# A graph-attention layer whose tile loop forms both one-hot matrices on TensorE instead of ScalarE

## Chip, cores and metric

The kernel runs on one NeuronCore of a Trainium2 chip. The metric is device time in microseconds for one execution of the whole program; lower is better. All times of the profile are microseconds (us) unless marked ns.

## What is computed

A four-head graph-attention layer over 12,500 nodes (256 features) and 200,000 edges, then a residual and a layer norm:

```python
feats  = relu(x @ w1 + b1) @ w2 + b2                      # per head, 64 wide
hid    = relu(concat(feats[src], feats[dst], weight) @ a1 + ab1)   # 129 wide
e      = leaky_relu(hid @ a2 + ab2, 0.2)                  # one number for each edge and head
w      = exp(e - max(e))
pooled = segment_sum(w * feats[dst], src) / (segment_sum(w, src) + 1e-10)
out    = layernorm(x + pooled of the four heads side by side)
```

## The kernel before

**Stages.** A first stage sorts the edges by window (a window is 125 nodes that share `src % 100`) and computes, for each node, the two tables that the edges need: `p_table` (the source's part of `hid`, split in three bf16 parts, read a window at a time) and `qf_table` (the destination's part and its features, 776 f32, gathered a row for each edge). A short bulk stage then turns the sorted edges, 13 blocks of 128 tiles, into records. The tile loop follows, and a last stage divides and normalises.

**Tile loop.** 1664 tiles of 128 edges, 8 tiles to a step, 208 steps; three steps are one body of a hardware loop. `step(i, k)` is written once for each engine, and each engine runs its own list in order; semaphores join them. An offset `off` in a call means that this engine works on the step `k + off`.

- TensorE, for each tile `j` of step k: `hidden_src` (L995) multiplies the turned one-hot `onehot_t` (128 edges as columns; rows 0 to 124 say which node of the window is the edge's source, rows 125 to 127 carry the three bf16 parts of the edge weight) with the window's rows, three bf16 parts in two pieces (L1003, six products), and adds the last 258 gathered columns by an f32 product with the identity (L1007). Then `sum_up` (L985) multiplies the straight one-hot `onehot` (edges as rows) with the weighted features of the step two before (L990, f32).
- VectorE adds the gathered rows, takes the four dot products with `a2` (L1596, L1606; the last read of a tile's PSUM frees it, `s_z_free`), runs the running-maximum chain between tiles 0 to 2 of each step, and adds the sums to `acc` (L1655).
- ScalarE scales the gathered features by the edge's weight, four activations for each tile (`weight`, L1191), takes the exponentials, and builds the one-hots.
- GpSimd issues one gather for each tile (L761); SyncE loads the windows.

**The one-hots before.** For half a step (four tiles) of the step that comes next, `onehots` (L1212) takes on ScalarE |row - number| for each tile (L1220), copies the three weight parts (L1222) and clips 1 - distance (L1224) into one of 24 f32 slots of `onehot`. `turn` (L1010) transposes these four tiles by f32 products with the identity into PSUM bank 6 (L1016), and `take_turned` (L1203) copies the bank into `onehot_t` as bf16 (L1209). `turn(0, 1)` stands behind tile 2 of TensorE's step and serves tiles 4 to 7 of it; `turn(1, 0)` stands behind tile 6 and serves tiles 0 to 3 of the next step. On ScalarE `take_turned(1, 0)` stands behind the first tile's scaling. `records` holds four f32 for each edge: the row number, the weight's parts, the mask and the gather index; ScalarE's queue loads it two steps ahead (L1229).

Of the kernel before, what the change touches and what calls it, by code (L numbers as in the profile page):

```python
# [30 lines left out]
def gnn_layer(nc, x, src, dst, weight, W1, b1, W2, b2, A1, ab1, A2, ab2, out):  # L31
# [5 lines left out]
    P = 128  # L37
# [51 lines left out]
    records = nc.dram_tensor("records", (P * NT, 4), F32, kind="Internal").ap()  # L89
# [4 lines left out]
    with ctx:  # L94
# [14 lines left out]
        iota_row = sb("iota_row", [P, WN])  # L109
# [17 lines left out]
        shift_all = sb("shift_all", [P, NSB, H])  # L127
        last_sb = sb("last_sb", [P, W], I32)
        end_prev = sb("end_prev", [1, W], I32)
        win_pack = sb("win_pack", [1, NT // 4], I32)  # L130
# [3 lines left out]
        win_of = onehot[0:1, :, :].rearrange("p t n -> p (t n)").bitcast(I32)[:, 0:NT]  # L134
        row_tmp = onehot_t[0:1, :, :].rearrange("p t n -> p (t n)").bitcast(I32)[:, 0:NT // 4]
        assert NT <= RING * P
# [105 lines left out]
        rec_all = z[:, 0:NT * 4].rearrange("p (t n) -> p t n", n=4)  # L242
# [5 lines left out]
        shift_flat = shift_all[:, :, :].rearrange("p s h -> p (s h)")  # L248
# [39 lines left out]
        s_win_iota = sem("s_win_iota")  # L288
        s_stage = [sem(f"s_stage{n}") for n in range(4)]
        s_field_mm = sem("s_field_mm")  # L290
        s_dst_low = sem("s_dst_low")
        s_field_a = sem("s_field_a")
        s_field_b = sem("s_field_b")
        s_rec_st = sem("s_rec_st")
# [5 lines left out]
        s_passed_c = sem("s_passed_c")  # L300
# [10 lines left out]
        s_bias_part = sem("s_bias_part")  # L311
# [14 lines left out]
        s_row_dist = sem("s_row_dist")  # L326
# [29 lines left out]
        s_c_const = sem("s_c_const")  # L356
# [64 lines left out]
        assert BULK * P == NT  # L421

# [63 lines left out]
        def _(sp):  # L486
# [96 lines left out]
            sp.dma_start(rec[:, 0:SB, :].rearrange("p t n -> p (t n)"), rec_d[:, 0:SB * 4]).then_inc(s_rec[0], 16)  # L583
            sp.wait_ge(s_rec[0], 16)
            sp.sem_inc(s_start, 1)
# [18 lines left out]
            sp.dma_start(shift_rows.rearrange("(a s) h -> a (s h)", a=1), shift_flat[0:1, :]).then_inc(s_c_shifts, 16)  # L604
# [16 lines left out]
        def _(pool):  # L621
# [7 lines left out]
            pool.iota(iota_row[:, :], [[1, WN]], base=1, channel_multiplier=0, allow_small_or_imprecise_dtypes=True).then_inc(s_const, 1)  # L629
# [13 lines left out]
            pool.tensor_scalar(minus_b, ident[:, :], -1.0, None, ALU.mult).then_inc(s_bias_part, 1)  # L643
# [1126 lines left out]
```

## Time and profile before

| what | value |
|---|---|
| median of 3 runs | 4587.56 us (4586.69 to 4587.84) |
| profiled execution, its own time | 4587.18 us |
| its span (first to last instruction) | 4585.4 us |
| busy share of the span | TensorE 90%, VectorE 89%, ScalarE 72%, GpSimd 51% |
| mean granted TensorE clock | 0.977 of full speed |

Sorting and tables end at about 1268 us, the bulk stage at about 1310 us, the tile loop at about 4468 us; the rest is the last stage. Busy shares over the span are means over these stages. Idle time of an engine that is not what the next step waits for costs nothing.

### The profile page before, as it was taken

To read this page: it belongs to the slowest core of one execution; us is meant where nothing else is said; L and a number is where in the kernel's file an instruction comes from. 1 tells how busy PE (TensorE), PEld (TensorE's weight loads), DVE (VectorE), ACT (ScalarE), POOL (GpSimd) and SP (SyncE) were. 2 spreads that over 40 slices of the span, in tenths; PEclk is the share of its full clock that TensorE was granted. 3 is DMA by queue.
4 is the path that set the end of the run, shared out by engine and by line. 5 is a ranking of instruction groups with operands and counts; after the bars stand their busy time and mean duration, and the time that the engine had idled before them with its cause. 6 is when DMAs were issued, how large, how long until landed. Compare 5 with 4: busy or idle time off the path is not lost.

```text
span 4585.4 us, 128801 instructions
## 1 busy us (share of the span) xinstructions
PE 4132.6 (90%) x25516; PEld 2946.2 (64%) x25517; DVE 4094.2 (89%) x21278; ACT 3319.3 (72%) x11283; POOL 2340.7 (51%) x2495
## 2 busy tenths in 40 slices
PE   2599999999889999999999999999999999999990
PEld 1255555555567777777777777777777777777760
DVE  8888888888779999999999999999999999999988
ACT  1244444444468888888888888888888888888875
POOL 5444444444445555555555555555555555555535
PEclk9799999999989999999999999999999999999995
DMA  2144444444477777777777777777777777777757
GB/s 90 42 99 89 104 96 91 102 96 93 99 220 224 228 223 226 222 224 226 225 224 223 225 227 221 225 225 226 226 220 223 227 226 223 223 226 224 218 157 224
DMA packets 266911, 851.78 MB, mean 186 GB/s; under 512 B 107916, under 2 KB 109584, under 8 KB 266861
## 3 DMA queue, kind: packets, MB, share of 16 engines
q0 software_dynamic: 169920, 673.54, 52.8%
q1 hardware_dynamic: 63543, 160.18, 11.7%
q10 hardware_dynamic: 33398, 17.49, 1.5%
q8 instruction: 20, 0.33, 0.0%
q14 instruction: 30, 0.25, 0.0%
HBM read 739.10 MB, written 111.90 MB: 186 GB/s over the span
## 4 chain that ended last, share of the span: by engine, by line
PE 38%; ACT 28%; issue 3%; DVE 2%; DMA 0%; ACTq 0%; POOL 0%; DVEq 0%; SPq 0%; POOLq 0%
ACT z L1191 19%; PE psum L1003 16%; PE psum L1007 9%; PE psum L990 9%; ACT onehot L1220 4%; ACT onehot_t L1209 3%; PE psum L1016 3%; ACT onehot L1224 2%; PE psum L971 1%; DVE z L1727 1%; DVE z L1720 1%; PE psum L1027 0%; ACT onehot L1222 0%; DVE z L1743 0%; DVE z L1738 0%
## 5 line engine op out<-in xcount | busy, mean ns | idle before, releaser
L761 POOL DMA_INDIRECT z<-qf_table,rec x1664 | 1605.9, 965 | 1458.8 <-PE psum L990 1038.6
L1191 ACT ACTIVATE z<-z 128x64 f32<-128x64 f32 x6656 | 1651.1, 335 | 0.0
L1003 PE MATMUL psum<-p_win,onehot_t 128*128 x9984 | 1409.7, 274 | 87.2 <-ACT onehot_t L1209 67.0
L1003 PEld LDWEIGHTS psum<-p_win,onehot_t 128*128 128x128 bf16 x9984 | 966.5, 97 | 541.6 <-issue 213.0
L990 PE MATMUL psum<-z,onehot 128*128 128x260 f32 x3328 | 1031.9, 392 | 3.8 <-DVE acc L1655 3.5
L1007 PE MATMUL psum<-z,ident 128*128 128x258 f32 x3328 | 1002.2, 383 | 0.0
L1606 DVE SCALAR_TENSOR_TENSOR z<-z,a_b 128x129 f32<-128x129 f32 x3328 | 881.4, 289 | 3.7 <-issue 0.2
L1606 DVE SCALAR_TENSOR_TENSOR z<-psum,a_b 128x129 f32<-128x129 f32 x3328 | 827.5, 286 | 0.0
L721 POOL DMA_INDIRECT sorted_rows<-z x300 | 475.0, 1583 | 635.9 <-DVE z L1484 487.3
L1596 DVE TENSOR_TENSOR z<-z,psum 128x258 f32<-128x258 f32 x1664 | 698.0, 419 | 98.5 <-PE psum L1007 97.2
L1655 DVE TENSOR_TENSOR acc<-acc,psum 125x260 f32 x1664 | 701.5, 422 | 26.2 <-PE psum L990 4.1
L990 PEld LDWEIGHTS psum<-z,onehot 128*128 128x128 f32 x3328 | 577.2, 190 | 97.5 <-DVE acc L1655 24.7
L1209 ACT ACTIVATE onehot_t<-psum 128x512 bf16<-128x512 f32 x416 | 243.6, 586 | 444.3 <-PE psum L1016 444.3
L1220 ACT ACTIVATE onehot<-iota_row,rec 128x125 f32<-128x125 f32 x1664 | 525.6, 389 | 19.3 <-PE psum L990 13.4
L1007 PEld LDWEIGHTS psum<-z,ident 128*128 128x128 f32 x3328 | 501.9, 190 | 20.4
L1426 DVE TENSOR_REDUCE z<-psum 125x4 f32<-125x400 f32 x400 | 229.0, 572 | 186.8 <-PE psum L833 182.9
L868 PE MATMUL psum<-acc 128*128 128x500 f32 x800 | 377.4, 593 | 0.0
L1111 ACT ACTIVATE acc<-psum,acc 128x500 f32<-128x500 f32 x200 | 135.6, 678 | 279.5 <-PE psum L868 279.5
L1471 DVE TENSOR_TENSOR acc<-z 125x1280 bf16<-125x1280 bf16 x400 | 327.0, 818 | 1.9 <-issue 1.9
L1133 ACT ACTIVATE acc<-psum 125x516 bf16<-125x516 f32 x300 | 181.6, 605 | 184.1 <-PE psum L896 104.7
L1016 PE MATMUL psum<-ident,onehot 128*128 128x128 f32 x1664 | 261.5, 280 | 55.9 <-ACT onehot L1224 55.9
L1224 ACT ACTIVATE onehot<-onehot,ones_f 128x500 f32<-128x500 f32 x416 | 298.1, 717 | 0.0
(230 smaller groups left out, 4602.9 us busy)
## 6 DMA issues: line engine op xcount, KB each, us to landing
p_table<-acc SPq DMA_DIRECT2D x100, 338.6 KB
p_win<-p_table SPq DMA_DIRECT2D x100, 338.6 KB
z<-qf_table,rec POOLq DMA_INDIRECT x1664, 4.5
qf_table<-acc SPq DMA_DIRECT2D x75, 339.5 KB
acc<-in_x_dram SPq DMA_DIRECT2D x25, 448.0 KB
z<-in_x_dram SPq DMA_DIRECT2D x20, 560.0 KB
out_dram<-z ACTq DMA_DIRECT2D x20, 560.0 KB
qf_table<-z SPq DMA_DIRECT2D x25, 339.5 KB
```

Source lines behind the costliest of these rows:

```text
L721: pool.indirect_dma_start(out=sorted_rows, out_offset=bass.IndirectOffsetOnAxis(ap=row_i[0:KB[k], (b - 3) % 2, k:k + 1], axis=0), in_=rows ...
L761: pool.indirect_dma_start(out=z_t[:, o + j, :], out_offset=None, in_=qf_table, in_offset=bass.IndirectOffsetOnAxis(ap=rec[:, o + j, 3:4].b ...
L990: pe.matmul(psum[:, 4 + j % 2, 0:H * HF], onehot[:, slot, :], z_t[:, slot, ZW:QW], start=True, stop=True)\
L1003: mm = pe.matmul(to, onehot_t[:, j, :], p_flat[:, bass.ds((w % 2) * (3 * ZW) + (part * ZW + o), n)], start=(part == 0), stop=(part == 2 an ...
L1007: mm = pe.matmul(z_two(slot), ident[:, :], z_t[:, slot, NA:ZW], start=False, stop=True, skip_group_check=True)
L1016: mm = pe.transpose(psum[:, 6, j * P:(j + 1) * P], onehot[:, ((k + off) * SB + u * HALF_SB + j) % RING, :], ident[:, :])
L1191: op = act.activation(z_t[:, slot, o:o + DO], z_t[:, slot, o:o + DO], ACT.Copy, scale=z_t[:, slot, o + DO:o + HF])
L1220: op = act.activation(onehot[:, oo + j, 0:WN], iota_row[:, :], ACT.Abs, scale=-1.0, bias=rec[:, oo + j, 0:1])
L1224: act.activation(onehot[:, oo:oo + HALF_SB, 0:WN], onehot[:, oo:oo + HALF_SB, 0:WN], ACT.Relu, scale=-1.0, bias=ones_f[:, 0:1]).then_inc(s ...
L1596: dve.tensor_tensor(own, own, z_one(slot), ALU.add).then_inc(s_z_added, 1)
L1606: return dve.scalar_tensor_tensor(out=own, in0=of, scalar=0.0, in1=a2_b[:, h * AT:(h + 1) * AT], op0=ALU.max, op1=ALU.mult, accum_out=e_ra ...
L1655: dve.tensor_tensor(a, a, psum[0:WN, 4 + j % 2, 0:H * HF], ALU.add).then_inc(s_acc, 1)
```

## The change

Both one-hots become a clipped product: for an edge with row r and a node number c, 1 - (r - c)^2 = 2rc - r^2 + 1 - c^2 is 1 where r = c and at most 0 elsewhere. Two operands of five bf16 rows hold it: `edge_k` (r, the two bf16 parts of r^2, and two rows of ones; one tile is 128 columns) and `node_k` (2c, -1, -1, and the two parts of 1 - c^2).

- `turn` is now one product with `node_k` as weights and four tiles of `edge_k` moving (512 columns); `take_turned` clips it at 0 into rows 0 to 124, and a small transfer from `row_feats` brings rows 125 to 127, on ScalarE's queue (`s_edge_w`).
- New `rows_of`: four products, each with one tile of `edge_k` as weights and `node_k` moving (128 columns), into the same bank 6; `onehots` is one clip of that bank. The straight one-hots are made for the step before the last (second half, at the start of the step) and for the last step (first half, in its middle), into 12 slots instead of 24.
- On ScalarE `take_turned(1, 0)` moves behind the second tile's scaling. The new `load_edges` loads `edge_k` one step ahead. `records` shrinks to two f32. The new waits on TensorE: `sum_up` on `s_onehot`, `hidden_src` on `s_edge_w`, `turn` on `s_edge_k` and on the clip that empties bank 6.
- Bulk stage: TensorE transposes three fields instead of six; ScalarE and GpSimd write six rows for each tile (row, its square in two parts, three weight parts) into `row_feats`. A few constants, semaphores and table rows move.

```diff
-    records = nc.dram_tensor("records", (P * NT, 4), F32, kind="Internal").ap()
+    records = nc.dram_tensor("records", (P * NT, 2), F32, kind="Internal").ap()
+    row_feats = nc.dram_tensor("row_feats", (NT, 6, P), BF16, kind="Internal").ap()
...
-        iota_row = sb("iota_row", [P, WN])
...
-        onehot = sb("onehot", [P, RING, P])
+        OH = 3 * HALF_SB
+        onehot = sb("onehot", [P, OH, P])
         onehot_t = sb("onehot_t", [P, SB, P], BF16)
-        rec = sb("rec", [P, RING, 4])
+        rec = sb("rec", [P, RING, 2])
...
+        rows_k = sb("rows_k", [P, SPB * SB * P // 2 + P // 2])
...
+        K0, KR = 32, 5
+        edge_k = rows_k[K0:K0 + KR, 0:SPB * SB * P // 2].bitcast(BF16).rearrange("p (s t n) -> p s t n", s=SPB, t=SB)
+        node_k = rows_k[K0:K0 + KR, SPB * SB * P // 2:].bitcast(BF16)
...
+        def onehot_slot(k, j):
+            return (k * 2 + j // HALF_SB) % 3 * HALF_SB + j % HALF_SB
...
-                sp.wait_ge(s_field_a, g + 1)
+                sp.wait_ge(s_field_a, 2 * g + 2)
+                sp.dma_start(rec_d[:, g * P * 2:(g + 1) * P * 2], rec_all[:, g * P:(g + 1) * P, :].rearrange("p t n -> p (t n)")).then_inc(s_rec_st, 16)
                 sp.wait_ge(s_field_b, g + 1)
-                sp.dma_start(rec_d[:, g * P * 4:(g + 1) * P * 4], rec_all[:, g * P:(g + 1) * P, :].rearrange("p t n -> p (t n)")).then_inc(s_rec_st, 16)
+                sp.wait_ge(s_square, 3 * g + 3)
+                sp.dma_start(row_feats[g * P:(g + 1) * P, :, :], plane[:, g % 2, :, :]).then_inc(s_plane_st[g % 2], 16)
...
+            sp.wait_ge(s_const, 26)
+            sp.dma_start(node_k[:, :], node_rows[0:1, :, :]).then_inc(s_const, 16)
+            for n in range(2):
+                sp.wait_ge(s_plane_st[n], 16 * ((BULK + 1 - n) // 2))
...
+            pool.iota(r[:, 0, :], [[1, P]], base=1, channel_multiplier=0, allow_small_or_imprecise_dtypes=True).then_inc(s_const, 1)
+            pool.memset(q[:, 1:3, :], -1.0)
...
+            pool.tensor_scalar(q[:, 0, :], r[:, 0, :], 2.0, None, ALU.mult)
...
+            pool.tensor_scalar(r[:, 2, :], r[:, 1, :], -1.0, 1.0, ALU.mult, ALU.add).then_inc(s_const, 1)
...
+            for g in range(BULK):
+                row = stage[:, g % 4, :].rearrange("p (s f) -> p f s", f=NF)[:, 0, :]
+                sq = square[:, g % 2, :]
+                pool.wait_ge(s_stage[g % 4], g // 4 * 16 + 16)
+                since(pool, s_plane_st[g % 2], g // 2 * 16)
+                pool.tensor_tensor(sq, row, row, ALU.mult).then_inc(s_square, 1)
+                pool.wait_ge(s_square, 3 * g + 1)
+                pool.tensor_copy(plane[:, g % 2, 1, :], sq).then_inc(s_square, 1)
+                pool.wait_ge(s_square, 3 * g + 2)
+                pool.tensor_tensor(plane[:, g % 2, 2, :], sq, plane[:, g % 2, 1, :], ALU.subtract).then_inc(s_square, 1)
...
-                for f in range(NF):
-                    mm = pe.matmul(psum[:, g % 2 * 6 + f // 3, f % 3 * P:(f % 3 + 1) * P],
+                since(pe, s_field_a, 2 * g - 2)
+                for f in range(3):
+                    mm = pe.matmul(psum[:, g % 2 * 6, f * P:(f + 1) * P],
...
+                    if j % HALF_SB == 0:
+                        pe.wait_ge(s_onehot, (i * SPB + (k + off)) * 2 + j // HALF_SB + 1)
...
-                    pe.matmul(psum[:, 4 + j % 2, 0:H * HF], onehot[:, slot, :], z_t[:, slot, ZW:QW], start=True, stop=True)\
+                    pe.matmul(psum[:, 4 + j % 2, 0:H * HF], onehot[:, onehot_slot(k + off, j), :], z_t[:, slot, ZW:QW], start=True, stop=True)\
...
+                        pe.wait_ge(s_edge_w[j // HALF_SB], (i * SPB + k) * 16 + 16)
...
-                    group = (i * SPB + (k + off)) * 2 + u
-                    pe.wait_ge(s_onehot, group + 1)
-                    since(pe, s_oht, group)
+                    group, kn = (i * SPB + (k + off)) * 2 + u, (k + off) % SPB
+                    if u == 0:
+                        pe.wait_ge(s_edge_k[kn], i * 16 + ((k + off) // SPB + 1) * 16)
+                    since(pe, s_onehot, group - 3)
+                    pe.matmul(psum[0:WN, 6, 0:HALF_SB * P], node_k[:, 0:WN], edge_k[:, kn, u * HALF_SB:(u + 1) * HALF_SB, :].rearrange("p t n -> p (t n)"),
+                              start=True, stop=True).then_inc(s_oht_mm, 1)
+                def rows_of(off, u):
+                    group, kn = (i * SPB + (k + off)) * 2 + u, (k + off) % SPB
+                    if live(i, k, off + 1 + u):
+                        pe.wait_ge(s_oht, group + 4)
+                    else:
+                        pe.wait_ge(s_onehot, group)
                     for j in range(HALF_SB):
-                        mm = pe.transpose(psum[:, 6, j * P:(j + 1) * P], onehot[:, ((k + off) * SB + u * HALF_SB + j) % RING, :], ident[:, :])
-                    mm.then_inc(s_oht_mm, 1)
+                        mm = pe.matmul(psum[:, 6, j * P:(j + 1) * P], edge_k[:, kn, u * HALF_SB + j, :], node_k[:, :], start=True, stop=True)
+                    mm.then_inc(s_oh_mm, 1)
...
+                    if j == 0 and live(i, k, -2):
+                        rows_of(-2, 1)
                     if j == SB // 4 and live(i, k, 0):
                         turn(0, 1)
+                    if j == SB // 2 and live(i, k, -1):
+                        rows_of(-1, 0)
...
-                act.wait_ge(s_field_mm, g + 1)
-                act.activation(rec_all[:, g * P:(g + 1) * P, 1:3].bitcast(BF16)[:, :, 0:3],
-                               psum[:, g % 2 * 6 + 1, 0:3 * P].rearrange("p (f t) -> p t f", f=3), ACT.Copy).then_inc(s_field_b, 1)
+                act.wait_ge(s_stage[g % 4], g // 4 * 16 + 16)
+                since(act, s_plane_st[g % 2], g // 2 * 16)
+                of = stage[:, g % 4, :].rearrange("p (s f) -> p f s", f=NF)
+                act.activation(plane[:, g % 2, 0, :], of[:, 0, :], ACT.Copy)
+                act.activation(plane[:, g % 2, 3:6, :], of[:, 3:6, :], ACT.Copy).then_inc(s_field_b, 1)
...
-                    act.wait_ge(s_oht_mm, group + 1)
                     if live(i, k, off - 1):
                         act.wait_ge(s_z_mm, tile(off - 1, u * HALF_SB + HALF_SB - 1) + 2)
-                    act.activation(onehot_t[:, u * HALF_SB:(u + 1) * HALF_SB, :].rearrange("p t n -> p (t n)"),
-                                   psum[:, 6, 0:HALF_SB * P], ACT.Copy).then_inc(s_oht, 1)
+                    first = (i * SPB + (k + off)) * SB + u * HALF_SB
+                    act.dma_start(onehot_t[WN:P, u * HALF_SB:(u + 1) * HALF_SB, :],
+                                  row_feats[bass.ds(first, HALF_SB), 3:6, :].rearrange("t f n -> f t n")).then_inc(s_edge_w[u], 16)
+                    act.wait_ge(s_oht_mm, group + 1)
+                    act.activation(onehot_t[0:WN, u * HALF_SB:(u + 1) * HALF_SB, :].rearrange("p t n -> p (t n)"),
+                                   psum[0:WN, 6, 0:HALF_SB * P], ACT.Relu).then_inc(s_oht, 1)
                 def onehots(off, u):
                     group = (i * SPB + (k + off)) * 2 + u
-                    oo = ((k + off) * SB + u * HALF_SB) % RING
-                    act.wait_ge(s_rec[(k + off) % SPB], i * 16 + ((k + off) // SPB + 1) * 16)
-                    if live(i, k, off - 3):
-                        act.wait_ge(s_agg, tile(off - 3, u * HALF_SB + HALF_SB - 1) + 1)
-                    for j in range(HALF_SB):
-                        op = act.activation(onehot[:, oo + j, 0:WN], iota_row[:, :], ACT.Abs, scale=-1.0, bias=rec[:, oo + j, 0:1])
-                    op.then_inc(s_row_dist, 1)
-                    act.activation(onehot[:, oo:oo + HALF_SB, WN:P], rec_b[:, oo:oo + HALF_SB, 2:5], ACT.Copy)
-                    act.wait_ge(s_row_dist, group + 1)
-                    act.activation(onehot[:, oo:oo + HALF_SB, 0:WN], onehot[:, oo:oo + HALF_SB, 0:WN], ACT.Relu, scale=-1.0,
-                                   bias=ones_f[:, 0:1]).then_inc(s_onehot, 1)
+                    oo = onehot_slot(k + off, u * HALF_SB)
+                    act.wait_ge(s_oh_mm, group + 1)
+                    if live(i, k, -3):
+                        act.wait_ge(s_agg, tile(-3, (1 - u) * HALF_SB + HALF_SB - 1) + 1)
+                    act.activation(onehot[:, oo:oo + HALF_SB, :].rearrange("p t n -> p (t n)"), psum[:, 6, 0:HALF_SB * P], ACT.Relu).then_inc(s_onehot, 1)
                 def load_records():
                     kn = (k + 2) % SPB
                     act.dma_start(rec[:, kn * SB:(kn + 1) * SB, :].rearrange("p t n -> p (t n)"),
-                                  rec_d[:, bass.ds((i * SPB + (k + 2)) * (SB * 4), SB * 4)]).then_inc(s_rec[kn], 16)
+                                  rec_d[:, bass.ds((i * SPB + (k + 2)) * (SB * 2), SB * 2)]).then_inc(s_rec[kn], 16)
+                def load_edges():
+                    kn = (k + 1) % SPB
+                    act.dma_start(edge_k[0:3, kn, :, :], row_feats[bass.ds((i * SPB + (k + 1)) * SB, SB), 0:3, :].rearrange("t f n -> f t n"))\
+                       .then_inc(s_edge_k[kn], 16)
+                if live(i, k, -2):
+                    onehots(-2, 1)
+                if live(i, k, 1):
+                    load_edges()
                 if live(i, k, 0):
                     take_turned(0, 1)
-                if live(i, k, 1):
-                    onehots(1, 0)
                 if live(i, k, -1):
                     exps()
                 if live(i, k, 2):
                 for j in range(SB):
                     if live(i, k, -1):
                         weight(j)
-                    if j == 0 and live(i, k, 1):
+                    if j == 0 and live(i, k, -1):
+                        onehots(-1, 0)
+                    if j == 1 and live(i, k, 1):
                         take_turned(1, 0)
-                    if j == SB // 2 and live(i, k, 1):
-                        onehots(1, 1)
```

## Rows read from the trace of the kernel before

**Rows 1.** Busy time in the tile loop, 1329 to 4436 us; columns named in its head line.
```profile
core 0: us, PE busy (x) PEld busy (x) DVE busy (x) ACT busy (x) POOL busy (x), PEclk, DMA share, GB/s
1329.00:4436.00 3107.00, 2972.43 (x18725) 2250.63 (x18724) 2901.16 (x18322) 2655.12 (x9859) 1693.24 (x2061) 1.00 0.77 224
```

**Rows 2.** Waits in that stretch: waiter, releaser, us in total, times, longest.
```profile
ACT onehot_t L1209 <- PE psum L1016: 435.9, 207, 3.2
...
DVE z L1596 <- PE psum L1007: 85.6, 266, 0.5
...
DVE head_max L1632 <- PE psum L1022: 65.9, 139, 0.5
```

**Rows 3.** Timeline of ScalarE, one step: start, us from start to end, instruction.
```profile
2003.62 0.60 ACT L1209 ACTIVATE onehot_t<-psum 128x512 bf16<-128x512 f32 x1 [2.01 <-PE psum L1016]
2004.12 3.92 ACT L1191 ACTIVATE z<-z 128x64 f32<-128x64 f32 x16
2007.94 1.26 ACT L1220 ACTIVATE onehot<-iota_row,rec 128x125 f32<-128x125 f32 x4
...
2009.86 2.96 ACT L1191 ACTIVATE z<-z 128x64 f32<-128x64 f32 x12
2012.72 0.57 ACT L1209 ACTIVATE onehot_t<-psum 128x512 bf16<-128x512 f32 x1
```

**Rows 4.** Timeline of TensorE's matmuls, same step and the next.
```profile
2002.91 0.60 PE L1016 MATMUL psum<-ident,onehot 128*128 128x128 f32 x4
...
2010.01 0.66 PE L1016 MATMUL psum<-ident,onehot 128*128 128x128 f32 x4 [0.35 <-ACT onehot L1224]
2010.50 0.27 PE L1022 MATMUL psum<-ident,tile_max 128*4 128x128 f32 x1
...
2012.55 0.71 PE L990 MATMUL psum<-z,onehot 128*128 128x260 f32 x2
2013.73 0.94 PE L1003 MATMUL psum<-p_win,onehot_t 128*128 x6 [0.48 <-ACT onehot_t L1209]
...
2015.38 0.82 PE L1003 MATMUL psum<-p_win,onehot_t 128*128 x6
...
2016.92 0.82 PE L1003 MATMUL psum<-p_win,onehot_t 128*128 x6
2017.58 0.60 PE L1007 MATMUL psum<-z,ident 128*128 128x258 f32 x2
2018.02 0.60 PE L1016 MATMUL psum<-ident,onehot 128*128 128x128 f32 x4
...
2025.11 0.66 PE L1016 MATMUL psum<-ident,onehot 128*128 128x128 f32 x4 [0.35 <-ACT onehot L1224]
```

**Rows 5.** Timeline of VectorE: the last PSUM read of tile 2.
```profile
2012.55 0.08 DVE L1606 DVE_READ_ACCUMULATOR z<-psum,a_b 128x1 f32 x1
```

**Rows 6.** ScalarE's sequencer: the address step ahead of `take_turned(0, 1)`, 2010.6 to 2010.9 us.
```profile
L1208 ACTq ALU_OP  x1: 35/35/35, 2010.7 to 2010.7; - x1
```

**Rows 7.** Timeline of TensorE in the sort stage, over 1246.18:1246.22, over 1246.22:1246.30, and after.
```profile
1246.19 0.22 PE L855 MATMUL psum<-z 96*128 96x96 bf16 x1 [0.53 <-ACT z L1090]
...
1246.19 0.26 PE L855 MATMUL psum<-z 96*128 96x96 bf16 x2 [0.53 <-ACT z L1090]
...
1246.54 0.23 PE L858 MATMUL psum<-z 101*128 101x2 bf16 x3
```

**Rows 8.** A record load, and ScalarE's DMA queue over 2014.7:2018, then 404.3:408 (a two-row load).
```profile
2014.74 0.34 ACTq L1229 DMA_DIRECT2D rec<-records  x1
...
q10 hardware_dynamic: 144, 0.02, 3.4%
...
q10 hardware_dynamic: 4, 0.01, 0.6%
```

**Rows 9.** Timeline of the bulk stage, one turn of ScalarE, and TensorE's whole.
```profile
1271.43 35.06 PE L971 MATMUL psum<-ident,z 128*128 128x128 f32 x156 [8.37 <-DMA z<-sorted_rows]
...
1277.07 0.75 ACT L1172 ACTIVATE z<-psum 128x384 bf16<-128x384 f32 x1
1277.64 1.85 ACT L1174 ACTIVATE acc<-zero_col 128x2000 f32<-128x2000 f32 x1
```

**Rows 10.** GpSimd's elementwise product in the last stage, by line and form.
```profile
L788 POOL TENSOR_TENSOR z<-z 125x1280 f32<-125x1280 f32 x4 | 12.5, 3146 | 17.6 <-DVE z L1720 17.6
```

More of the change, by code:

```diff
@@ L287, in gnn_layer @@
         s_scat = sem("s_scat")
-        s_win_iota = sem("s_win_iota")
         s_stage = [sem(f"s_stage{n}") for n in range(4)]
         s_field_mm = sem("s_field_mm")
-        s_dst_low = sem("s_dst_low")
         s_field_a = sem("s_field_a")
         s_field_b = sem("s_field_b")
+        s_square = sem("s_square")
+        s_plane_st = [sem(f"s_plane_st{n}") for n in range(2)]
         s_rec_st = sem("s_rec_st")
@@ L325, in gnn_layer @@
         s_rec = [sem(f"s_rec{n}") for n in range(SPB)]
-        s_row_dist = sem("s_row_dist")
+        s_edge_k = [sem(f"s_edge_k{n}") for n in range(SPB)]
+        s_edge_w = [sem(f"s_edge_w{n}") for n in range(2)]
+        s_oh_mm = sem("s_oh_mm")
         s_onehot = sem("s_onehot")
@@ L708, in _ @@
[L708 to L711 removed]
+            pool.wait_ge(s_parts, N_PARTS)
+            pool.tensor_scalar(minus_b, ident[:, :], -1.0, None, ALU.mult).then_inc(s_parts, 1)
+            pool.tensor_copy(hml[rows3, 0, :], bias).then_inc(s_parts, 1)
@@ new lines, in _ @@
+            pool.wait_ge(s_parts, 11)
+            pool.tensor_scalar(rest[rows3, 1, :], hml[rows3, 1, :], ident[rows3, 1:2], None, ALU.mult).then_inc(s_parts, 1)
+            pool.wait_ge(s_parts, 12)
+            pool.tensor_tensor(rest[rows3, 0, :], rest[rows3, 0, :], rest[rows3, 1, :], ALU.add).then_inc(s_parts, 1)
+            pool.wait_ge(s_parts, 13)
+            pool.tensor_scalar(rest[rows3, 1, :], hml[rows3, 2, :], ident[rows3, 2:3], None, ALU.mult).then_inc(s_parts, 1)
+            pool.wait_ge(s_parts, 14)
@@ L713, in _ @@
+            pool.tensor_tensor(hml[rows3, 3, :], rest[rows3, 0, :], rest[rows3, 1, :], ALU.add).then_inc(s_parts, 1)
             pool.wait_ge(s_empty, 1 + 16 * N_EMPTY)
@@ L1278, in _ @@
             ta, ua, ra = edge_t[0:EP, :], edge_f[0:EP, :], edge_row[0:EP, :]
+            dve.memset(edge_k, 1.0).then_inc(s_const, 1)
             dve.wait_ge(s_src, 16)
@@ L1566, in _ @@
                 own = rec_all[:, g * P:(g + 1) * P, :]
-                dve.tensor_copy(own[:, :, 3], of[:, 2, :]).then_inc(s_dst_low, 1)
-                dve.tensor_copy(own[:, :, 0], of[:, 0, :])
-                dve.wait_ge(s_dst_low, g + 1)
-                dve.scalar_tensor_tensor(out=own[:, :, 3].bitcast(I32), in0=of[:, 1, :], scalar=float(P), in1=own[:, :, 3], op0=ALU.mult, op1=ALU.add)
-                dve.tensor_scalar(own[:, :, 2:3].bitcast(BF16)[:, :, 1], of[:, 0, :], 0.0, LOW, ALU.is_equal, ALU.mult)                   .then_inc(s_field_a, 1)
+                dve.tensor_copy(own[:, :, 1], of[:, 2, :]).then_inc(s_field_a, 1)
+                dve.tensor_scalar(own[:, :, 0], of[:, 0, :], 0.0, LOW, ALU.is_equal, ALU.mult)
+                dve.wait_ge(s_field_a, 2 * g + 1)
+                dve.scalar_tensor_tensor(out=own[:, :, 1].bitcast(I32), in0=of[:, 1, :], scalar=float(P), in1=own[:, :, 1], op0=ALU.mult, op1=ALU.add).then_inc(s_field_a, 1)
             dve.wait_ge(s_acc_zero, 1 + BULK)
```

94 lines of the change are left out of this document (47 added, 47 removed).

## The prediction, made before the changed kernel was run

> **What bounds the kernel now.** I read the page's slices first: the tile loop fills more than two thirds of the span, so one step of it is the unit. Over 3107 us of it [rows 1] VectorE is busy 2901.16 and TensorE 2972.43; neither is full, and ScalarE, at 2655.12, is the least busy of the three. The sum of waits comes next: ScalarE waits 435.9 us for TensorE's transposes, VectorE 85.6 us for the hidden product and 65.9 us for the turned maximum [rows 2]. That is a ring of waits, not a full engine, and the timelines show it closed. The reader is to follow one turn of it [rows 3, 4]:
>
> - TensorE starts `turn(1, 0)` at 2002.91; ScalarE starts its copy at 2003.62 (0.71 later) and goes on at 2004.12 (0.50);
> - 16 scalings to 2007.94 (3.82, so 0.239 each), one-hots to 2009.86 (1.92), 12 scalings to 2012.72 (2.86), copy for `turn(0, 1)` 0.57;
> - TensorE's `hidden_src(4)` starts 0.44 after that copy's end, at 2013.73, with an idle mark of 0.48 put down to it;
> - from there to the next `turn(1, 0)` at 2018.02 are 4.29.
>
> The sum is 0.71 + 0.50 + 3.82 + 1.92 + 2.86 + 0.57 + 0.44 + 4.29 = 15.11, which is the period (2018.02 less 2002.91). So 3107 us are 205.6 steps, and in each ScalarE's list from `turn(1, 0)` to the copy for `turn(0, 1)` stands on the path. VectorE's own work is 2901.16 / 205.6 = 14.11 a step: that is the floor, and what can be had is at most 1.0 of 15.11.
>
> **The change, part by part.** *One-hots leave that list.* The 1.92 between the scalings go, and so do the 1.9 of the other half behind the copy. In their place each half has one clip of 512 columns out of PSUM, the shape of L1209: 0.50 until ScalarE goes on.
>
> *The path that takes its place.* `turn(0, 1)` may now write bank 6 only when `onehots(-2, 1)` has emptied it, and on ScalarE that clip stands behind the last scaling. From `turn(1, 0)`:
>
> - product to ScalarE: 0.71 less three transposes of 0.11 (four plus the next instruction's lead are 0.49, 2010.01 to 2010.50), less the last's 0.11, plus 512 columns. A bf16 product of 258 columns is 0.11 (six of them from 2016.92 to 2017.58) [rows 4], so 512 are 0.22: 0.49;
> - the copy 0.50; scalings of tiles 2 to 7, 24 x 0.239 = 5.73;
> - the clip until TensorE goes: 0.50 plus 0.15 (TensorE's 2010.01 less ScalarE's 2009.86 [rows 3, 4]), 0.65.
>
> That makes 7.37. TensorE's own way over the same stretch is 2018.02 to 2025.11 less the marked wait of 0.35, with 0.22 for 0.43 of transposes and `rows_of` added: about 6.8. So TensorE waits for ScalarE's clip here, some 0.6 a step.
>
> - `turn(0, 1)` to `hidden_src(4)`: 2010.01 to 2012.55 is 2.54, the sum product behind it 0.44 (1.54 from tile to tile, less 1.10 for 2016.92 to 2018.02) and 0.10 for its slower start, less 0.49 of transposes, plus 0.27 for the 512 columns and their weight load: 2.86;
> - `hidden_src(4)` to `turn(1, 0)`: without a stall in front 1.54 + 1.54 + 1.10, plus `rows_of(-1, 0)`.
>
> *`rows_of`.* No product with five rows by 128 columns is in the trace. Two bf16 products of 96 columns with weights of their own end 0.04 apart (0.22 and 0.26 [rows 7]): the low bound, scaled to 128 columns 0.05 each, 0.2 in all. Three of them with a wait in between took 0.35 (1246.19 to 1246.54), 0.117 each: the high bound, 0.47. I take 0.06 each, 0.24, since the two that ran without a wait are nearest. So this stretch is 4.42.
>
> The new period by this ring: 7.37 + 2.86 + 4.42 = 14.65, 0.46 less than 15.11.
>
> The Trainium skill ("TensorE: Matmul & The Clock Gate", sections "LDWEIGHTS (loading the stationary operand)" and "The mechanism") says that a weight load costs its columns over 1.2 ns whatever the rows, and overlaps running products only in another row group. By it four tiles would take about 4 x 0.16 = 0.64, an estimate from that page, and the period would come to 15.05. The 0.04 between two products with two weight loads does not bear that out for bf16; the rule is a rival below.
>
> *What else meets there.* `hidden_src(4)` also waits until VectorE has freed tile 2's PSUM, which hangs on `turn(0, 1)` by way of the maximum: 2010.01 to 2012.63 [rows 4, 5], 2.62, now 2.40. A product that had to wait starts 0.44 after its last wait opens (the copy's end 2013.29 to 2013.73), which gives 2.84 against 2.86: nothing to spare. I allow 0.10 of the bounds 0 and 0.3 for this and for two more semaphore waits a step on TensorE. **14.75 it is, 0.36 less a step, 205.6 x 0.36 = 74 us.**
>
> *The transfers.* ScalarE's queue has four DMA issues a step in place of one, 0.34 each [rows 8]. `take_turned(0, 1)`'s transfer must land before `hidden_src(4)` at 7.37 + 2.86 = 10.2 in the ring, 9.8 if the restart is counted. When is it issued? ScalarE's sequencer did the address step of that copy at 2010.7, while the copy ran at 2012.72 [rows 3, 6]: it runs about 2.0 ahead unless a semaphore stops it, and those that stand here (bank 6 filled after tile 0, tile 7 done) opened long before. So the two issues come near 4.9 to 5.6. A record load issued at 2014.74 had all its 144 packets by 2018.0 [rows 8], under 3.3 us in the loop's traffic. Landing is by 8.9, and the transfer costs nothing while ScalarE runs ahead; without that cover it is issued near 6.9 and lands by 10.2, 0.4 too late. `edge_k` has a whole half step more, and the rows for `turn(1, 0)` have the two tiles behind it.
>
> *Moved and costed at nothing.* The straight one-hots are made later: the second half at 7.4, for `sum_up` at about 11.8, the first half a half step ahead of its use. `take_turned(1, 0)` behind one more scaling: ScalarE waited 2.01 there. The exponentials behind it wait for VectorE as before. Twelve slots: the slots of tile 3 and 7 of the step three back are read before the clip. GpSimd gathers as before.
>
> *Bulk stage.* TensorE's 13 turns take 35.06, 2.70 each, ScalarE 0.57 + 1.85 = 2.42 in each [rows 9]. Half the transposes go; ScalarE's copies are 128 and 384 columns now, some 0.3 more: 2.7. GpSimd's three squares are 128 columns each, 3.146 x 128 / 1280 = 0.31 [rows 10], about 1 a turn. So this stage stays, with one store and its landing at the end: +3, bounds 0 and +8.
>
> **Sum.** The profiled execution's own time is 4587.18, 0.4 below the median shown. 4587.2 - 74 + 3 = **4516 us**. A change within 0.2% (9 us) is what a measurement of this kernel can't tell from none.
>
> **Rivals.**
>
> - *ScalarE's clip hides as well.* If TensorE need not wait at `turn(0, 1)`, VectorE's 14.11 and about 0.2 of gaps in its chain set the period: 14.3, 205.6 x 0.81 = 167 less, 4423. For it: TensorE alone needs some 14.0. Against it: 7.37 against 6.8.
> - *TensorE takes back what ScalarE gives.* With `rows_of` at 0.47 or more and the waits at 0.3 the period is 15.05 to 15.1: 4578 to 4590, no change. The skill's rule on weight loads named above would make it so. Against it: the 0.04.
> - *The weight rows land late (slower).* The place is `hidden_src(4)`, the price is one for one: 4.42 and 0.12 of slower start stand behind it, so landing later than 15.11 - 4.54 - 0.44 = 10.1 after `turn(1, 0)` makes the kernel slower. A late issue (6.9) with 3.8 to land gives 10.7 and 15.7 a step: 205.6 x 0.6 = 123 and 3 more, 4713; with 3.4 it is about 4630. Against it: the sequencer's lead and the 3.3. For it: three rows may use few DMA engines. A two-row load left 4 packets in the queue, a 128-row load 144 [rows 8]. The Trainium skill ("DMA: Bandwidth & Descriptors", section "Why a DMA increments its semaphore by 16 and not by 1") says that the largest number up to 16 that divides the slowest dimension is used, the lowest-numbered engines: three here, for both transfers. The 4 packets (two rows, two semaphore writes) agree. Eight and four pieces then queue on three engines: I let that add up to 0.6 to the 3.3.
>
> **Chances.** Forecast's kind (14.55 to 14.95 a step, 4475 to 4560) 0.60; clip hidden 0.13; nothing left 0.11; late rows 0.16. Faster than by 0.2%: 0.60 + 0.13 = 0.73, within 0.11, slower 0.16. The range from 4425 to 4605 leaves out the lower half of the second case and most of the last, under 0.2.
>
> **What the profile after would show.** Right: waits of ScalarE for L1016's line gone or short, no idle mark at `hidden_src(4)`, a new one on `turn` put down to ScalarE's clip (some 120 us in all), ScalarE's busy time down by about 3.8 - 1.1 = 2.7 a step (560 us), a step of 14.75. Wrong: an idle mark on the hidden product that ends with a DMA; `rows_of` over 0.4; VectorE without idle time; a bulk stage longer than 43 us.

## The result: 4630 us, slower

The changed kernel takes 4630.05 us (median of 4, 4629.1 to 4633.9) against 4587.56 us, a ratio of 1.0095 with an interval of 1.0077 to 1.0112. The forecast was 4516, with 4425 to 4605 as its range: wrong in sign, and outside the range. The profiled execution took 4629.29 us, its span is 4627.5 us.

The sum over the tile loop of the changed kernel, in the stretch of [rows 1], says at once which engine it is:

```profile
core 0: us, PE busy (x) PEld busy (x) DVE busy (x) ACT busy (x) POOL busy (x), PEclk, DMA share, GB/s
1329.00:4436.00 3107.00, 3094.45 (x18880) 2143.33 (x18879) 2861.51 (x18078) 2082.33 (x7714) 1703.70 (x2034) 1.00 0.77 222
```

TensorE is busy 3094 of 3107 us, 122 more than before; ScalarE lost 573 us of work, VectorE is less busy since it does fewer steps in the same time. The granted clock is 1.00, so the products themselves did not slow down. The waits in that stretch:

```profile
ACT onehot_t L1273 <- PE psum L1061: 539.9, 406, 5.0
...
PEld psum L1072 <- issue: 136.0, 406, 0.3
DVE z L1661 <- PE psum L1052: 111.5, 291, 0.7
PEld psum L1061 <- issue: 88.5, 264, 0.3
DVE head_max L1697 <- PE psum L1078: 84.2, 201, 0.6
...
PEld psum L1061 <- ACT onehot L1283: 61.5, 143, 0.8
```

The wait of ScalarE for the turned bank has grown from 435.9 to 539.9 [rows 2], and its count of 406 is two copies a step: 203 steps, 3107 / 203 = 15.31 a step against 15.11. TensorE's matmuls hardly wait: by line, 5.2 us for the weight rows (`s_edge_w`) and 0.4 for ScalarE's clip in front of `turn`. But in the rows for weight loads (PEld) stands a new pair: the load path is idle before every visit of `rows_of` (L1072, 406 times) and 264 visits of `turn` (L1061), 136.0 / 406 = 0.33 each time, with "issue" as the cause, so with no semaphore behind it. The other 143 visits of `turn` end with ScalarE's clip, after 61.5 / 143 = 0.43, only 0.1 longer. One step of TensorE's matmuls, from `turn(0, 1)` to the next:

```profile
2005.07 0.60 PE L1052 MATMUL psum<-z,ident 128*128 128x258 f32 x2
2005.60 0.42 PE L1061 MATMUL psum<-rows_k 5*125 5x512 bf16 x1
2005.95 0.27 PE L1078 MATMUL psum<-ident,tile_max 128*4 128x128 f32 x1
...
2008.54 0.92 PE L1048 MATMUL psum<-p_win,onehot_t 128*128 x6
2009.30 0.60 PE L1052 MATMUL psum<-z,ident 128*128 128x258 f32 x2
2009.84 0.39 PE L1072 MATMUL psum<-rows_k 5*128 5x128 bf16 x4
2010.16 0.70 PE L1034 MATMUL psum<-z,onehot 128*128 128x260 f32 x2
2010.70 0.82 PE L1048 MATMUL psum<-p_win,onehot_t 128*128 x6
...
2012.90 0.60 PE L1052 MATMUL psum<-z,ident 128*128 128x258 f32 x2
2013.43 0.42 PE L1061 MATMUL psum<-rows_k 5*125 5x512 bf16 x1
2013.78 0.70 PE L1034 MATMUL psum<-z,onehot 128*128 128x260 f32 x2
2014.32 0.82 PE L1048 MATMUL psum<-p_win,onehot_t 128*128 x6
...
2020.12 0.60 PE L1052 MATMUL psum<-z,ident 128*128 128x258 f32 x2
2020.74 0.42 PE L1061 MATMUL psum<-rows_k 5*125 5x512 bf16 x1
```

And the weight load of the `turn` at 2013.43, from the timeline of the load path:

```profile
2013.42 0.13 PEld L1061 LDWEIGHTS psum<-rows_k 5*125 5x125 bf16 x1 [0.34 <-issue]
```

The identity pair is followed 0.44 later by a full product [rows 4]; here `rows_of` follows it after 0.54 (2009.30 to 2009.84) and `turn` after 0.53. Behind either, the sum pair takes 0.54 to the next hidden product in place of 0.44. A visit costs what lies between identity pair and next hidden product, less the 0.44 + 0.44 of an unbroken run:

- `rows_of`: 0.54 + 0.32 + 0.54 - 0.88 = 0.52. Its four products are some 0.06 apart (0.32 less the way out), as forecast; about 0.30 is in and out;
- `turn(1, 0)`: 0.53 + 0.35 + 0.54 - 0.88 = 0.54, where the transposes took 0.43 (2018.02 [rows 4] to 2018.45);
- `turn(0, 1)`, with the transpose of four columns behind it: 0.53 + 0.35 until that one starts, where it was 0.44 + 0.49, so 0.05 less.

That is 2 x 0.52 + 0.11 - 0.05 = 1.10 more TensorE work a step. Before, TensorE stood 0.51 at `turn(0, 1)` (identity pair at 2009.06, `turn` at 2010.01 [rows 4], less 0.44) and 0.64 at `hidden_src(4)` (2012.55 to 2013.73 [rows 4], less 0.54): 15.11 less 1.15 is 13.96 of work. The two lines of the kernel before that [rows 4] leaves out:

```profile
2009.06 0.60 PE L1007 MATMUL psum<-z,ident 128*128 128x258 f32 x2
...
2018.45 0.60 PE L990 MATMUL psum<-z,onehot 128*128 128x260 f32 x2
```

Now it is 13.96 + 1.10 = 15.06, and the step shown is 15.14; the 0.08 is the short wait for ScalarE's clip at its last `turn` (2020.12 to 2020.74 is 0.62, for 0.53). Nothing is left to hide the rest behind: where a window comes late (one stall of 0.60 in the next step) or the loop body turns round, the step is longer, and the mean is 15.31. Over the whole loop, from `turn(1, 0)` to `turn(1, 0)`, every third step has a median of 15.53 and the other two have 15.08 and 15.14; in the kernel before all three were 15.08 to 15.10.

The trace of before already held this price, in the only visit of few rows in its tile loop, the product `max_to_all` of four rows (timeline of TensorE, kernel before):

```profile
2011.71 0.60 PE L1007 MATMUL psum<-z,ident 128*128 128x258 f32 x2
2012.24 0.38 PE L1027 MATMUL psum<-max_diag,ones_f 4*128 4x4 f32 x2
```

That is 0.53 on the way in, and for the sum pair behind it the prediction itself has "0.10 for its slower start", at that place and at no other visit.

### The profile page after: what moved, and what is told of

Same layout as the page of the kernel before. It is cut to its first block, busy times and chain, and to the rows that moved or that the text cites. A ratio compares the mean times of both kernels' runs of the same rounds, so it can differ in the third digit from the quotient of the medians.

```text
span 4627.5 us, 130435 instructions
## 1 busy us (share of the span) xinstructions
PE 4285.7 (93%) x25854; PEld 2851.4 (62%) x25855; DVE 4079.7 (88%) x21266; ACT 2770.2 (60%) x9216; POOL 2391.8 (52%) x2541
## 4 chain that ended last, share of the span: by engine, by line
PE 67%; DVE 2%; DMA 2%; ACT 1%; issue 1%; POOL 0%; ACTq 0%; DVEq 0%; SPq 0%; POOLq 0%
PE psum L1048 24%; PE psum L1034 19%; PE psum L1052 15%; PE psum L1061 3%; PE psum L1072 3%; PE psum L1083 1%; PE psum L1078 1%; DMA onehot_t<-row_feats 1%; DVE z L1792 1%; DVE z L1785 1%; ACT z L1252 0%; DMA p_win<-p_table 0%; ACT acc L1236 0%; DVE z L1808 0%; DVE z L1671 0%
## 5 line engine op out<-in xcount | busy, mean ns | idle before, releaser
L1034 PE MATMUL psum<-z,onehot 128*128 128x260 f32 x3328 | 1097.9, 412 | 2.1 <-DVE acc L1720 2.1
L1034 PEld LDWEIGHTS psum<-z,onehot 128*128 128x128 f32 x3328 | 542.9, 189 | 151.5 <-issue 49.1
L1273 ACT ACTIVATE onehot_t<-psum 125x512 bf16<-125x512 f32 x416 | 248.4, 597 | 563.8 <-PE psum L1061 563.8
L1259 ACT ACTIVATE z<-e_sh 128x32 f32<-128x32 f32 x208 | 54.6, 262 | 427.3 <-DVE e_sh L1711 427.3
L1671 DVE DVE_READ_ACCUMULATOR z<-psum,a_b 128x1 f32 x3328 | 275.2, 83 | 0.0
L1671 DVE DVE_READ_ACCUMULATOR z<-z,a_b 128x1 f32 x3328 | 272.9, 82 | 0.0
```

Source lines behind the costliest of these rows:

```text
L1034: pe.matmul(psum[:, 4 + j % 2, 0:H * HF], onehot[:, onehot_slot(k + off, j), :], z_t[:, slot, ZW:QW], start=True, stop=True)\
L1273: act.activation(onehot_t[0:WN, u * HALF_SB:(u + 1) * HALF_SB, :].rearrange("p t n -> p (t n)"), psum[0:WN, 6, 0:HALF_SB * P], ACT.Relu).t ...
L1671: return dve.scalar_tensor_tensor(out=own, in0=of, scalar=0.0, in1=a2_b[:, h * AT:(h + 1) * AT], op0=ALU.max, op1=ALU.mult, accum_out=e_ra ...
```

## Experiments

Theory A: TensorE pays when the number of rows of its products changes, each way. Theory B: the added waits and register steps of its sequencer delay it.

### All 128 rows

```diff
-        K0, KR = 32, 5
+        K0, KR, KN = 0, 5, 128
+        edge_n = rows_k[K0:K0 + KN, 0:SPB * SB * P // 2].bitcast(BF16).rearrange("p (s t n) -> p s t n", s=SPB, t=SB)
+        node_n = rows_k[K0:K0 + KN, SPB * SB * P // 2:].bitcast(BF16)
...
-            dve.memset(edge_k, 1.0).then_inc(s_const, 1)
+            dve.memset(edge_n, 1.0)
+            dve.memset(node_n, 0.0).then_inc(s_const, 1)
...
-    node_k[:, 0:WN], edge_k[:, kn, u * HALF_SB:(u + 1) * HALF_SB, :]
+    node_n[:, 0:WN], edge_n[:, kn, u * HALF_SB:(u + 1) * HALF_SB, :]
...
-    edge_k[:, kn, u * HALF_SB + j, :], node_k[:, :]
+    edge_n[:, kn, u * HALF_SB + j, :], node_n[:, :]
```

The two tables that shared row 0 of that tile got a tile of their own. 

> Both operands of the two new products have 128 rows in place of 5 (the rows behind the fifth are ones times zeros); all else stays, the waits on TensorE too. Theory A, change of row count: TensorE cannot load weights of few rows while a product of 128 rows runs, nor the other way round, so each visit of turn and rows_of pays about 0.1 on the way in and 0.1 to 0.2 on the way out. By it the gaps around L1061 and L1072 go: from the identity product to rows_of 0.44 in place of 0.53, a visit of rows_of costs 0.22 to 0.44 in place of 0.53, one of turn 0.22 in place of 0.55 and 0.45; the step on TensorE alone falls from 15.14 to 14.0 to 14.4, ScalarE's clip becomes the limit at about 14.65, time 4500 to 4540. Theory B, the added waits and register steps of TensorE's sequencer hold the next weight load: nothing of that changes, 4620 to 4640.

4558.59 us, ratio 0.9939 (0.9922 to 0.9955): 71 us faster than the changed kernel and faster than before, by nothing but 123 rows of zeros. Its timeline of TensorE:

```profile
2012.60 0.60 PE L1055 MATMUL psum<-z,ident 128*128 128x258 f32 x2
2013.03 0.38 PE L1064 MATMUL psum<-rows_k 128*125 128x512 bf16 x1
2013.25 0.60 PE L1037 MATMUL psum<-z,onehot 128*128 128x260 f32 x2
2013.68 0.82 PE L1051 MATMUL psum<-p_win,onehot_t 128*128 x6
...
2015.88 0.60 PE L1055 MATMUL psum<-z,ident 128*128 128x258 f32 x2
2016.32 0.39 PE L1075 MATMUL psum<-rows_k 128*128 128x128 bf16 x4
2016.54 0.66 PE L1037 MATMUL psum<-z,onehot 128*128 128x260 f32 x2
2017.03 0.82 PE L1051 MATMUL psum<-p_win,onehot_t 128*128 x6
...
2020.30 0.43 PE L1064 MATMUL psum<-rows_k 128*125 128x512 bf16 x1 [0.47 <-ACT onehot L1286]
...
2023.16 0.85 PE L1051 MATMUL psum<-p_win,onehot_t 128*128 x6
...
2027.63 0.38 PE L1064 MATMUL psum<-rows_k 128*125 128x512 bf16 x1
```

And the weight load of the `turn` at 2013.03:

```profile
2012.82 0.14 PEld L1064 LDWEIGHTS psum<-rows_k 128*125 128x125 bf16 x1
```

The gaps are gone: 0.43 and 0.44 on the way in; a visit of `turn` is 0.43 + 0.22 + 0.43 - 0.88 = 0.20, one of `rows_of` 0.44 + 0.22 + 0.49 - 0.88 = 0.27. The weight load now runs 0.21 ahead of its product, beside the identity pair, where with five rows it started 0.01 ahead. Waits and register steps are the same, so B falls. And now the ring of the prediction appears, with its mark on `turn`: 2013.03 to 2020.30 is 7.27 (forecast 7.37), to `hidden_src(4)` 2.86 (2.86), to the next `turn(1, 0)` 4.47 (4.42); 14.60 for 14.65. The time is above the 4500 to 4540 expected because other steps of this run are longer: two of three have a median of 14.61 and 14.69, every third 15.45, and the mean is 14.99 (TensorE waits 31.3 us for VectorE's sum where the body turns round, and now and then over 1 us at `hidden_src(4)`).

### 64 rows

Against the kernel with 128 rows:

```diff
-        K0, KR, KN = 0, 5, 128
+        K0, KR, KN = 64, 5, 64
```

> As the kernel with 128 rows, but with 64 rows, in partitions 64 to 127. Theory A in its narrow form (any product that does not use all 128 rows pays): 4620 to 4640, gaps of 0.53 as with five rows. A in a wide form (only products of 32 rows or fewer pay): as with 128 rows, 4500 to 4540. Theory B: 4620 to 4640.

4627.29 us, ratio 1.0088 (1.0071 to 1.0105), as with five rows. Its timeline has 2003.70 for the identity pair and 2004.22 for `turn`, 0.52, and the same exit:

```profile
2007.91 0.60 PE L1055 MATMUL psum<-z,ident 128*128 128x258 f32 x2
2008.44 0.40 PE L1075 MATMUL psum<-rows_k 64*128 64x128 bf16 x4
2008.77 0.71 PE L1037 MATMUL psum<-z,onehot 128*128 128x260 f32 x2
2009.31 0.82 PE L1051 MATMUL psum<-p_win,onehot_t 128*128 x6
```

So of A's two forms the wide one (only 32 rows or fewer pay) falls: 64 rows pay what 5 pay. Row counts between 64 and 128 were not tried here. Nor is it the partition where the rows begin: 64 rows from partition 64, five from 32 and the four of `max_to_all` from 0 all pay, 128 from 0 don't.

### `rows_of` in two visits

```diff
-                    for j in range(HALF_SB):
+                    for j in range(v * 2, v * 2 + 2):
...
-                        rows_of(-2, 1)
+                        rows_of(-2, 1, 0)
+                    if j == 1 and live(i, k, -2):
+                        rows_of(-2, 1, 1)
```

The other half likewise. 

> rows_of issues its four products in two visits of two, the second behind the next tile; same eight products a step, same semaphores, two more changes of shape each way. Theory A: each further visit costs the fixed part of one, 0.53 less four products of 0.055 is 0.31; two of them are 0.62 a step on a full TensorE, 205.6 x 0.62 = 127 us, about 4757. Theory B (no wait is added): 4630 to 4645. Theory C, the cost lies in the products themselves: 4625 to 4640.

4794.4 us (4784 to 4800), 164 us slower than the changed kernel with the same products: C and B fall. A visit of two products shows 0.53 + 0.21 + 0.54 - 0.88 = 0.40, so two are 0.80 for 0.52: 2 x 0.28 x 205.6 = 115 us. The other 49 of the 164 (37 more than A's 127) are not explained; VectorE waits more in this run (157.6 us for hidden products, 123.3 for the turned maximum).

### `rows_of` beside the product of four rows

```diff
-                    if j == SB // 2 and live(i, k, -1):
-                        rows_of(-1, 0)
...
                         max_to_all()
+                        rows_of(-1, 0)
```

> Five rows; the rows_of in the middle of the step stands right behind max_to_all, a product of four rows in f32, so that one of the three visits of few rows a step and a half is shared. Theory A: one way in and one way out less, 0.2 to 0.31 a step of a full TensorE, 41 to 64 us, 4565 to 4590. If each product pays by itself whatever stands ahead of it: 4625 to 4640.

4584.66 us (median of 10), ratio 0.9992 (0.9982 to 1.0001): 45 us less than the changed kernel, 0.22 a step, by moving four products next to two others. The timeline shows no gap between them; they start 0.01 apart and alternate, so a change from four rows to five pays nothing:

```profile
2012.67 0.60 PE L1052 MATMUL psum<-z,ident 128*128 128x258 f32 x2
2013.19 0.27 PE L1083 MATMUL psum<-max_diag,ones_f 4*128 4x4 f32 x1
2013.20 0.34 PE L1072 MATMUL psum<-rows_k 5*128 5x128 bf16 x3
2013.33 0.25 PE L1083 MATMUL psum<-max_diag,ones_f 4*128 4x4 f32 x1
2013.38 0.21 PE L1072 MATMUL psum<-rows_k 5*128 5x128 bf16 x1
2013.57 0.46 PE L1034 MATMUL psum<-z,onehot 128*128 128x260 f32 x1
```

In two of three steps the median falls to 14.82 and 14.86 (from 15.08 and 15.14); the third, where the body turns round, stays at 15.52.

### Without `rows_of`, and the clip earlier

`rows_of` left out on TensorE (the straight one-hots are clipped from what `turn` left in the bank, which now has 128 rows, so the sums are of other edges):

```diff
-                        rows_of(-2, 1)
...
-                        rows_of(-1, 0)
...
-                    act.wait_ge(s_oh_mm, group + 1)
```

> rows_of is left out on TensorE: the straight one-hots are clipped from what turn left in the bank, so sums are of other edges; turn and all clips stay. Both theories: TensorE loses 2 visits of 0.53, its own step is 15.14 less 1.06, 14.1. What decides then is ScalarE's clip behind the last scaling: by the ring of the prediction less rows_of, 7.37 and 2.86 and 4.18, some 14.4 to 14.5 a step and 4440 to 4480. If the prediction was wrong on ScalarE too, 4550 or more.

4551.67 us, ratio 0.9925 (0.9908 to 0.9941): 78 us less than the changed kernel, not the 150 to 190 expected. TensorE stood at `turn` for the clip of ScalarE (60.3 us, and 138.8 on the weight load). So behind a TensorE without `rows_of` the ring through ScalarE's clip comes next. By the expectation, 4550 or more would mean that the forecast was wrong on ScalarE too; the trace does not bear that out. The median from `turn(1, 0)` to `turn(0, 1)` is 7.28 for 7.37; what is longer is `hidden_src(4)` to `turn(1, 0)` (4.52 for 4.18) and every third step (15.30, the others 14.70 and 14.74). The ring was then cut by moving the clip, once with 128 rows and once with five:

```diff
-                if live(i, k, -2):
-                    onehots(-2, 1)
...
                 for j in range(SB):
+                    if j == SB - 2 and live(i, k, -1):
+                        onehots(-1, 1)
                     if live(i, k, -1):
                         weight(j)
```

(with the count of its wait for the slots' readers one step on). 

> Operands of 128 rows, and ScalarE's clip of the second half (onehots(-2, 1), behind the last scaling) two tiles earlier, ahead of the scaling of tile 6 of the step before. With 128 rows alone the ring of the prediction held its length: turn(1, 0) to turn(0, 1) 7.27, to hidden_src(4) 2.86, to the next turn(1, 0) 4.47, and TensorE stood 0.45 a step at turn(0, 1) for that clip, with VectorE waiting behind it for the turned maximum. If the clip is what holds it, that wait goes, VectorE's 14.1 and its gaps decide, 14.3 to 14.5 a step, 4420 to 4470. If the loop's turn-round of every third step or the transfers hold it: 4530 to 4560.

> The clip two tiles earlier, with operands of five rows as in the changed kernel. Theory A: TensorE is full there by the changes of row count (14.9 a step without a wait), so an earlier clip takes away only the 0.1 that it stands at turn(0, 1): 4605 to 4630. If ScalarE's clip was the cause of the loss after all: 4500 or less.

128 rows: 4516.09 us, 0.9837 (0.982 to 0.9853), 42 us less than with the late clip. Five rows: 4615.67 us, 1.0062 (1.0045 to 1.0079), 14 us less. The rows are worth 71 us with the clip late and 100 with it early; the clip alone leaves the kernel slower than before. The 4420 to 4470 expected were missed: VectorE is busy 2907 of 3040 us of the loop there (1340 to 4380), and steps differ: the products for the turned maximum start at 2013.13, 2028.23 and 2042.80, 15.10 and 14.57 apart, and in the longer one TensorE waits at its end for VectorE's sum.

### Straight one-hots on ScalarE, and the weight rows' transfer

Only `turn` is new; `rows_of` is gone, ScalarE makes the straight one-hots from row numbers as before, `onehots(0, 0)` ahead of the exponentials and `onehots(0, 1)` behind tile 4's scaling.

```diff
-                        rows_of(-2, 1)
-                        rows_of(-1, 0)
...
+                    for j in range(HALF_SB):
+                        op = act.activation(onehot[:, oo + j, 0:WN], iota_row, ACT.Abs, scale=-1.0,
+                                            bias=rec[:, (k + off) % SPB * SB + u * HALF_SB + j, 2:3])
...
+                    act.activation(onehot[:, oo:oo + HALF_SB, 0:WN], onehot[:, oo:oo + HALF_SB, 0:WN], ACT.Relu, scale=-1.0,
+                                   bias=ones_f[:, 0:1]).then_inc(s_onehot, 1)
```

> turn is the new product of five rows, rows_of is gone: ScalarE makes the straight one-hots as before (distance, clip), for the step at hand and off the way to turn; records get the row number back as a third number, 24 slots as before. Theory A: TensorE pays two visits a step (0.45 and 0.55 for 0.44 each before), 14.0 to 14.1 without waits; the ring of before is cut, since turn waits for no one-hot. VectorE's 14.1 and its gaps, or ScalarE's list of 12.9 with its wait for the exponentials, decide: 14.4 to 14.8, 4440 to 4520. If TensorE's loss lies in turn and not in rows_of: 4570 or more.

4595.97 us (median of 10, 4586 to 4609), ratio 1.0016 (1.0005 to 1.0027): a miss by 76 us and more. The number meets the expectation's other case (4570 or more, the loss lies in `turn`), but the cause is another. What it ran into is the third rival, late weight rows. The line for it in TensorE's waits, with us in total, times and longest:

```profile
PE psum L1052 <- DMA onehot_t<-row_feats: 71.7, 76, 3.2
```

The longest of these, in the timeline of all engines:

```profile
2158.21 0.88 SPq L617 DMA_DIRECT2D p_win<-p_table  x2
...
2158.78 0.25 ACTq L1286 DMA_DIRECT2D rows_k<-row_feats  x1
2159.31 0.25 ACTq L1259 DMA_DIRECT2D onehot_t<-row_feats  x1
2159.49 0.43 PE L1065 MATMUL psum<-rows_k 5*125 5x512 bf16 x1
...
2166.22 0.94 PE L1052 MATMUL psum<-p_win,onehot_t 128*128 x6 [3.24 <-DMA onehot_t<-row_feats]
```

The transfer for `hidden_src(4)` is issued 0.18 ahead of `turn(0, 1)`, behind a window's load, and the hidden product comes 6.73 after `turn`, where the ring with 128 rows has 2.86. That is where ScalarE's list, longer by the one-hots, puts it; in the changed kernel it is issued 2.48 ahead (2018.26, `turn` at 2020.74). Here is the same transfer issued ahead of the scaling of tile 5 of the step before, in this kernel and in the one with 128 rows and the early clip (`load_weights` is that transfer, taken out of `take_turned`):

```diff
                 for j in range(SB):
+                    if j == SB - 3 and live(i, k, 0) and live(i, k, 1):
+                        load_weights(1, 1)
```

> The kernel without rows_of (straight one-hots on ScalarE, five rows in turn), with the same transfer issued ahead of the scaling of tile 5. Without that TensorE stood 0.57 a step at hidden_src(4), with an idle mark for the weight rows' transfer, issued at 2018.33 for a hidden product at 2021.95. If the late rows are what made it no faster than before: up to 117 us less, 4480 to 4530. If ScalarE's list is: 4580 or more.

> Operands of 128 rows, the early clip, and the transfer of the weight rows for tiles 4 to 7 issued ahead of the scaling of tile 5 of the step before, in place of behind the last scaling. With the early clip alone TensorE stood 0.15 a step on average at hidden_src(4), in some steps 1.6, where a window's load was in the queues at the same time as those rows. If the rows' late landing is what holds it there: 15 to 31 us less, 4485 to 4501. If it is the window itself: no change, 4510 to 4520.

The kernel without `rows_of` falls to 4504.83 us, 0.9819 (0.9802 to 0.9835), 91 us by where one transfer is issued, with the same `turn`, so `turn` was not what held it. The same line of its waits:

```profile
PE psum L1052 <- DMA onehot_t<-row_feats: 3.2, 4, 1.1
```

3.2 us for 71.7. The one with 128 rows falls to 4499.95 us, 0.9802 (0.9786 to 0.9818), 16 less: the fastest here, 130 us under the changed kernel and 89 under the one before. Two designs that share only `turn` end within 5 us, which speaks for a common limit. TensorE's largest wait for another engine is in both for VectorE's sum, and VectorE is busy 96% of the loop in either (2919 and 2918 us of 3040); but TensorE is busy 99% (3013 and 3010), so which of the two it is stays open.

## Why the prediction was wrong

**The step that failed.** "No product with five rows by 128 columns is in the trace ... I take 0.06 each, 0.24." The 0.06 was right and the 0.24 was not: a visit costs 0.52, because products of five rows among those of 128 are paid for on the way in and out, about 0.3 together. Two visits cost 1.04, where the sum had 0.48 in all; and `turn(1, 0)`, put at 0.22 in TensorE's own way, cost 0.54. The high bound for `rows_of`, 0.47, came from three products of one kind in a row, with no change between few rows and 128 in it, so it was no bound.

**What it made of the ring.** Forecast 7.37, 2.86 and 4.42; in the step shown 7.31 (2013.43 to 2020.74), 2.94 (2005.60 to 2008.54) and 4.89 (2008.54 to 2013.43), 15.14. The first has about the right length, but the room in it is gone: TensorE's own way, put at "about 6.8", is 7.22 (to the identity pair at 2020.12, and 0.53), so that it stands 0.09 for ScalarE's clip where some 0.6 had been forecast. (The 6.8 took off only the marked 0.35 of a stall of 0.51; with the whole of it taken off the estimate would have been 6.6.) The second is 0.08 over, since `turn` takes 0.35 to the next product for 0.27. The last is 0.47 over: 0.28 is `rows_of`, 0.09 the way into `turn(1, 0)`, and 0.10 a slower start of `hidden_src(4)` (2008.54 to 2009.30 for 0.66). The rest of the miss lies in steps where the loop turns round or a window is late, 15.31 on average less 15.14, for which the sum had no term: before, steps did not differ, with 1.15 of TensorE's stalls in each to take up such delays, and now there are none. (15.31 - 14.75) x 205.6 = 115 us; the miss is 114.

**What held.** ScalarE's way 7.27 for 7.37 and the ring 14.60 for 14.65 where TensorE was relieved, in two of three steps; ScalarE's work 573 us less for 560; no idle mark at `hidden_src(4)` as a rule, and the weight rows landed in time in the changed kernel (5.2 us of waits), issued 4.83 after `turn(1, 0)` (2013.43 to 2018.26) where 4.9 to 5.6 was expected. The bulk stage, put at +3 us, became shorter: the first `turn` behind it starts at 1311.80 for 1314.35.

**The rivals.** "TensorE takes back what ScalarE gives" was the right one, at a chance of 0.11, and capped at the old period, as if TensorE could at worst use up the room. A full engine has no such cap: from 15.1 on its added work lengthens the step one for one, so the slower end belonged to this rival too. "rows_of over 0.4", named as the sign of a wrong forecast, is what the profile shows. The rule on weight loads that the prediction weighed (the Trainium skill, "TensorE: Matmul & The Clock Gate", section "LDWEIGHTS (loading the stationary operand)") gave 0.64 for four tiles, near 0.52 in size but not for its reason: the four products are 0.06 apart, not 0.16. The page that bears on it is another: the Trainium skill ("TensorEngine Tiling (Array Packing)", section "Key Properties") says that a change of the tiling mode, not of the tile alone, drains the engine. By that rule, if products of 4, 5 and 64 rows count as another mode, which that section does not say, every visit pays and neighbours of few rows don't. The runs agree with that, with about 0.1 in, 0.1 out and a weight load laid bare, some 0.3 in all; that a drain is what happens inside is not shown. It was there to be read beside 0.53 at `max_to_all`.

## What to carry to other kernels

Price a product by its neighbours, not only by itself: a few-row product set between full-row ones cost TensorE 0.3 us a visit here, and zeros up to 128 rows, or a place beside another of few rows, took most of that back. When a change moves work to an engine that is idle only because it waits, add up that engine's own work first; once it is full, the slower case has no cap, and small stalls that its waits had covered come to light. When a ring is cut, look at what is issued from the middle of the list that is now shorter or longer: one transfer's place was worth 91 us in one version and 16 in another.

## What was not expected of the hardware

- 64 rows pay the same as 5 (0.53 in, 0.54 out), 128 nothing; a product of four rows in f32 and four of five rows in bf16, on other partitions, started 0.01 apart (2013.19 and 2013.20).
- Padding from 5 to 128 rows made four products no slower: 0.22 from `rows_of` to the sum pair, for 0.32 with five rows.
- The small transfer of the weight rows took up to 6.9 us from issue to the product that waited for it (2159.31 to 2166.22), when a window's load had been issued 1.1 us before it; 3.3 us had been forecast from a record load [rows 8].
